# A scatter on GpSimd that waits for TensorE's count of steps

## The diff under test

GpSimd's scatter gets a wait before columns 0, 6, 12 and 18 of each piece of 25 (`MARKS`). TensorE increments a new semaphore, `tensor_beats`, once for every second load in sums, once for every second batch in build, and once at the start of every plane in the passes. Mark number m (four a piece, counted from 0) waits until `tensor_beats` is at least m − 11 (`LEAD`); the first round's marks, 0 to 11, have nothing to wait for. No transfer, matmul or load is added or taken away.

```diff
+MARKS = (0, 6, 12, 18)
+LEAD = 11
...
+assert 4 * PIECES - 1 - LEAD <= BLOCK_ITEMS // (2 * LOADED) + ITEMS // (2 * BATCH) + 3 * PLANES and LEAD < 3 * len(MARKS)
...
-    rec_in, staged, passed, scattered = signals
+    rec_in, staged, passed, scattered, beats = signals
...
             for c in range(SC):
+                if c in MARKS:
+                    ahead = i * (3 * len(MARKS)) + (s * len(MARKS) + MARKS.index(c) - LEAD)
+                    if not isinstance(ahead, int) or ahead > 0:
+                        pool.wait_ge(beats, ahead)
+                        turnstile(pool, k["gate"], s, passed)
                 pool.indirect_dma_start(
...
                         for c in range(BATCH):
                             mm = pe.matmul(flat[:, ds(sums[c], FULL_W)], hot[s][:, c],
                                            attr[:, lo + n * BATCH + c], start=False, stop=True, skip_group_check=True)
+                            if c == 0 and n == 0 and u % 2 == 1:
+                                mm.then_inc(k["beats"], 1)
                         mm.then_inc(summed, 1)
...
+                    if s % 2 == 1:
+                        pe.sem_inc(k["beats"], 1)
                     for half in range(BATCH // HALF):
                         pe.wait_ge(evicted, turns_of[half])
...
                                 mm = pe.matmul(p_main[h][:, d, 0:3 * F], tiles[h][u][:, r - cuts[u], d * P:(d + 1) * P],
                                                flat[:, r], start=r == 0 and d == 0, stop=r == NB - 1, skip_group_check=True)
+                                if r == 0 and d == 0:
+                                    mm.then_inc(k["beats"], 1)
                         mm.then_inc(used[h][u], 1)
...
+            k["beats"] = ctx.enter_context(nc.semaphore("tensor_beats"))
```

More of the change, by code:

```diff
@@ L2146, in gnn_stack @@
                 plan_windows(nc, together, k, src, dst, in_rec, chunk_keys, lambda gathers: scatter_records(
-                    nc, k, together, recs, recs_rows, row, lin_rec, out_rec, (rec_in, staged, passed, scattered), gathers))
+                    nc, k, together, recs, recs_rows, row, lin_rec, out_rec, (rec_in, staged, passed, scattered, k["beats"]), gathers))
                 edge_sums(nc, together, k, ea64, in_rec, ea_sums)
```

## What the kernel has to compute

```python
edge_index = jnp.stack([src, dst])
x = _layernorm(x + _L0_gnn_ref(x, ..., edge_index))            # two sums of x[src] by dst, two products
x = _layernorm(x + _L1_gnn_ref(x, edge_attr_64, edge_index))   # sum of x[src] + x[dst] + edge_attr by dst
x = _layernorm(x + _L2_gnn_ref(x, edge_index, edge_weight, edge_attr_16, ...))  # a two-layer product per edge, sum by src
x = _layernorm(x + _L3_gnn_ref(x, edge_index, ...))            # normalised messages, sum by src
```

## The kernel as it stood

| | before |
|---|---|
| median of 3 runs | 9,262.18 us (9,253.48 to 9,292.34) |
| the profiled execution, its own time | 9,255.12 us |
| span of its trace | 9,253.5 us |
| mean granted clock of TensorE | 0.785 |
| busy share: PE, weight loads, DVE, ACT, POOL | 54%, 46%, 34%, 19%, 36% |
| mean DMA traffic | 96 GB/s |

### One profiled run, no edit

One profiled execution on the slowest core, in us unless ns is written; L12 is line 12 of the kernel. 1 busy time (PEld: TensorE's weight loads), 2 busy tenths in 40 slices (PEclk: granted clock), 3 DMA queues, 4 the chain that ended last, 5 costly groups with the idle time before them and its releaser, 6 DMA issues. The chain is left out here.

```text
span 9253.5 us, 125569 instructions
## 1 busy us (share of the span) xinstructions
PE 4967.1 (54%) x41151; PEld 4291.7 (46%) x41153; DVE 3190.7 (34%) x5138; ACT 1771.3 (19%) x2505; POOL 3330.0 (36%) x3497
## 2 busy tenths in 40 slices
PE   0001111111111965554887677777777777777596
PEld 0001111111111942223887666667767667666396
DVE  7974000000000678882123233333333333333233
ACT  0100000000000047774000022222222222222142
POOL 0016677777777000000000044455545555544000
PEclk9995555555555999997898788898889898888697
DMA  1331211111111622125687522222222222223284
GB/s 44 137 138 38 43 33 28 30 31 29 29 29 29 134 81 92 83 97 206 253 341 287 188 73 75 74 77 76 76 74 78 76 78 79 76 75 68 54 231 120
DMA packets 909223, 892.68 MB, mean 96 GB/s; under 512 B 326321, under 2 KB 814287, under 8 KB 902806
## 3 DMA queue, kind: packets, MB, share of 16 engines
q1 hardware_dynamic: 796676, 725.60, 24.0%
q0 software_dynamic: 112464, 166.06, 6.9%
HBM read 708.64 MB, written 182.60 MB: 96 GB/s over the span
## 5 line engine op out<-in xcount | busy, mean ns | idle before, releaser
L1809 POOL DMA_INDIRECT edge_mlp_b_rows<-b_table,edge_mlp_recs x1664 | 1625.7, 977 | 3899.8 <-DMA edge_mlp_recs<-out_records 3347.3
L1034 POOL DMA_INDIRECT out_records<-nodes_scatter_recs,nodes_scatter_rows x1650 | 1604.4, 972 | 630.5 <-issue 627.0
L1169 PE MATMUL sums_p_sum<-sums_attr,sums_hot 128*128 128x122 f32 x3328 | 586.2, 301 | 1861.3 <-issue 1793.2
L1169 PEld LDWEIGHTS sums_p_sum<-sums_attr,sums_hot 128*128 128x128 f32 x3328 | 520.1, 218 | 1927.7 <-issue 1927.7
L1863 PE MATMUL edge_mlp_p_pre<-edge_mlp_hot_t,edge_mlp_a_blk 128*128 128x128 f32 x3328 | 785.7, 324 | 403.8 <-DVE edge_mlp_hot_t L1932 229.4
L1136 DVE TENSOR_TENSOR sums_hot<-sums_p_iota,near_of_item 128x1024 f32<-128x1024 f32 x208 | 254.3, 1224 | 2128.1 <-remote 1862.8
L1932 DVE CAST edge_mlp_hot_t<-edge_mlp_p_turned 128x512 f32<-128x512 bf16 x416 | 287.7, 692 | 1966.4 <-remote 987.5
L1863 PEld LDWEIGHTS edge_mlp_p_pre<-edge_mlp_hot_t,edge_mlp_a_blk 128*128 128x128 f32 x3328 | 609.2, 228 | 451.1 <-DVE edge_mlp_hot_t L1932 234.5
L1832 PE MATMUL edge_mlp_p_m<-edge_mlp_w,edge_mlp_h 128*128 128x128 f32 x3328 | 656.1, 321 | 293.3 <-ACT edge_mlp_h L1893 276.4
L1864 PE MATMUL edge_mlp_p_pre<-c_ident,edge_mlp_b_rows 128*128 128x128 f32 x3328 | 748.1, 312 | 0.0
L1832 PEld LDWEIGHTS edge_mlp_p_m<-edge_mlp_w,edge_mlp_h 128*128 128x128 f32 x3328 | 548.4, 207 | 358.4 <-ACT edge_mlp_h L1893 314.5
(11 more groups left out here) (447 smaller groups left out, 6731.2 us busy)
## 6 DMA issues: line engine op xcount, KB each, us to landing
sum_x_tiles<-edge_counts SPq DMA_DIRECT2D x168, 768.0 KB, 6.2
edge_mlp_a_blk<-a_table SPq DMA_DIRECT2D x1664, 64.0 KB
edge_counts<-build_plane SPq DMA_DIRECT2D x28, 3136.0 KB, 8.8
sum_z_tiles<-edge_counts SPq DMA_DIRECT2D x49, 1792.0 KB, 8.8
sum_y_tiles<-edge_counts SPq DMA_DIRECT2D x84, 768.0 KB, 6.2
sums_attr<-in_edge_attr SPq DMA_DIRECT2D x100, 512.0 KB
sum_x_tiles<-edge_counts SPq DMA_DIRECT2D x56, 832.0 KB, 6.2
out_records<-place_padding SPq DMA_DIRECT2D x104, 256.0 KB
```

What stands on the lines that cost most here:

```text
L1034: pool.indirect_dma_start(out=out_rec, out_offset=bass.IndirectOffsetOnAxis(ap=rows[s][:, c:c + 1], axis=0), in_=recs[s][:, c], in_offset= ...
L1169: mm = pe.matmul(flat[:, ds(sums[c], FULL_W)], hot[s][:, c], attr[:, lo + n * BATCH + c], start=False, stop=True, skip_group_check=True)
L1809: pool.indirect_dma_start(out=b_rows[s][:, c], out_offset=None, in_=b_tab, in_offset=bass.IndirectOffsetOnAxis(ap=recs[s][:, c, FE + 1:FE ...
```

## Forecast, written ahead of the run

The scatter was taken to throttle TensorE in sums. Start near 860, 252 beats of 12.2 us, stretches of 11, 120 and 110, and 50 for last planes end sum_y at 4,225, not 4,897: 8,590 us, range 7,800 to 9,450.

## Measured

Faster: a run takes 12.4% less time than it did.

The changed kernel takes **8,123.36 us** (median of 4 runs, 8,091.16 to 8,156.13) against 9,262.34 us for the kernel before (4 runs too): a ratio of 0.8765, with a 95% interval of 0.8724 to 0.8807. The profiled execution took 8,091.16 us, with a span of 8,089.5. Forecast were 8,590 us and a range of 7,800 to 9,450.

A forecast was written before the change was run, and what follows sets the result against it.

The forecast's parts named there:

- The bound: In sums, the scatter's transfers throttle TensorE: 586 us of matmuls and 1,861 us of idle time in 2,387 us.
- 7.1 us a beat: In sums, TensorE's natural need from one semaphore increment to the next: 64 records at the pace without the scatter.
- Step (3): At the start of sums the scatter, some 155 transfers done, reaches the limit of 11 at once; GpSimd waits, TensorE runs.
- step (4): Before sums, the scatter stops after marks 0 to 11 (75 transfers), so sums starts near 860 us instead of 930.
- GpSimd's 8.9: In the scatter, GpSimd's own time per mark: 8.7 us for the transfers and 0.2 us for the wait.
- The recovery: Before sums, time until TensorE is at pace again after the scatter's transfers stop: 9 us.
- c: Time from beat to beat while scatter and TensorE run in turn, 252 times from sums to sum_y: 12.2 us.
- edge_mlp's rate: GpSimd's gathers beside TensorE in edge_mlp, 1.94 us each with pauses: 12.1 us for 6.25 transfers, taken for the paced stages.
- the 8,583 of the sum: Whole kernel: the profiled execution's 9,255 us less the forecast saving of 672 us by the end of sum_y.
- GpSimd's pace: Rival, sums to sum_y: short bursts leave TensorE alone, 8.9 us a beat, 7,758 us; 8.9 to 10.5 has chance 0.17.
- The throttle outlasts the pause: Rival, sums to sum_y: 9.5 us of recovery follows every burst, 18.2 us a beat, 10,100 us; chance 0.17.

## Review

### Why the prediction was right, and where it was not

- **The bound**: right. Sums without the scatter takes 383 us (370 by my 7.1 us a beat), and 2,389 beside an unbroken train, whose waits hold nothing. One reading was loose: of the 1,861 us of idle time before the matmuls of sums, 1,793 are "issue", not all.
- **Step (3), that the waits bind at once**: right in sums and the passes, where groups of 6 or 7 stand with pauses of 2.2 us (sums) and 3.6 to 3.8 us (passes) in the median. The 155 transfers that I let GpSimd have done by the start of sums are the old kernel's; the changed one stops after 75, as step (4) says. In build the waits bind late, and the groups of 6 or 7 with 3 to 4 us between them that I named as a sign are not there: it has 18 and 19, with some 5 us. I had set TensorE's need (5.8 us a beat) beside GpSimd's 8.9 only to say that it is less, and did not ask whether a beat could be out before TensorE is slowed.
- **Step (4), before sums**: 838 instead of the forecast 860. The recovery was 3.5 us (807.7 to 811.2), not 9. I had taken the 9 from the scatter's long train beside sums; here it follows the plan's 19 gathers, a train of 24 us, and before that GpSimd had sent nothing for 38 us:

```profile
784.01 1.00 POOL L654 DMA_INDIRECT plan_early<-chunk_keys,plan_chunk_no  x1 [38.15 <-PE plan_p_b_turn L893]
...
806.76 0.95 POOL L654 DMA_INDIRECT plan_early<-chunk_keys,plan_chunk_no  x1 [0.30 <-issue]
...
811.21 0.29 ACT L919 ACTIVATE plan_of_key<-plan_p_c 128x128 f16<-128x128 f32 x1
```

- **c, the term that was mis-sized**: 12.2 us forecast, 10.3 measured: (525 + 1,466 + 338 + 274 for 22 planes of sum_y) / 252. By stage it is 10.1 in sums, 9.8 in build, 12.1 in sum_x, 12.5 in sum_y, so edge_mlp's rate was right for the passes alone (I forecast 340 us, they took 338 and 324) and too slow for sums (I forecast 600 to 700 us, it took 525) and build (about 1,800, 1,466). Of a step I gave TensorE 2 to 5 us beside the group; in sums it has some 7 at full pace. 252 x 1.87 = 471 us, with the 22 of step (4), is the whole distance from the 8,583 of the sum to the profiled 8,091.
- **The range and the rivals**: 7,800 to 9,450 holds the time. The forecast's own range, c from 10.5, does not: the time lies in the interval that I gave to GpSimd's pace (7,758 to 8,162, chance 0.17). Its mechanism is not what happened, as there are pauses; its reason for a low c, that groups of 6 or 7 end about where TensorE begins to be held, is, in sums. Build's 9.8 us a beat is luck: its transfers ran three marks at a time, which the prediction nowhere reckons with. I had put too much on edge_mlp as the nearest row, where steps wait for a gather's rows as well.
- **The throttle outlasts the pause** did not come, but a wait of another kind shows how near it was: groups of 16 us with pauses of 1.9 us gave nearly the whole gain back (9,196 us against 9,252).

### What to carry to other kernels

Where TensorE idles on "issue" beside GpSimd's indirect DMAs, compare its pace with and without them, and break the train: groups of five to seven with a pause of some 2 us cost build 11 to 47 us and sums 50 to 130, where the unbroken train cost sums 2,000. A wait for the slowed engine's own count may begin to hold only when that engine is already late, as in build, where closer marks help little (1,452 us against 1,495); a wait for one's own landing holds from the start, but it does not grow with need, so its group must be short enough. Spread such work over the stage that minds it least, and watch which end, the scatter's or the stages', the next stage waits for.

### What the runs showed of the hardware

- A pause of 1.9 us nearly restores TensorE after 8 us of transfers (sums 513 us) and does not after 16 us (2,301 us). Counted from the end of the last transfer, full pace without a break came back 8.6 us after the scatter's whole train, 3.3 after six transfers in sums, 2.6 after 19 transfers in build, and 3.5 after 19 gathers beside the plan. While it is held, TensorE's matmuls and weight loads start about 0.7 us or a multiple of that apart, in fp32 (1.4 us) as in build (0.7 to 1.4 us). Something seems to build up and drain; what it is stays open. Every time here comes with a trace and was taken while it was recorded, so it isn't known either whether the records have a part in it. The Trainium skill, "NOTIFIC — the notification-queue block", section "7.1 Overflow: three behaviours, one of which stalls the engine", says that the block which takes such records can hold up an engine; no run here shows whether that is what happens.
- One masking operation before 600 waits of TensorE and 448 of ScalarE made build 66 us longer where it ran alone (940 against 874), and only 29 beside the paced scatter.
